# A four-layer gated network on one core: an earlier pair bias, earlier weights, and deeper product keys

**Profile.** How to read it: one execution, slowest core, us unless ns; L and a number is a source line. 1 busy time by engine, 2 the same in 40 slices (tenths; PEclk the granted TensorE clock), 3 DMA queues, 4 the chain that set the end, 5 groups by cost and what they waited for, 6 DMA issues and landing times.

```text
span 2472.9 us, 39357 instructions
## 1 busy us (share of the span) xinstructions
PE 2158.3 (87%) x15753; PEld 1564.9 (63%) x15753; DVE 1209.8 (49%) x2673; ACT 731.7 (30%) x1465; POOL 509.2 (21%) x737
## 2 busy tenths in 40 slices
PE   6898899776888799997698799998997999998887
PEld 3555788533445799994355245576875677775587
DVE  3564122243344322224556787767751454445576
ACT  3432111222121111112243333322223334332553
POOL 3222100252222400004421222220000000000365
PEclk9998899888899799998799899998998999999888
DMA  2003677310101429992110111174311000000000
GB/s 90 2 2 135 255 284 282 103 28 6 37 9 60 166 83 331 330 334 75 31 36 2 51 69 68 69 276 175 111 34 69 1 1 1 1 18 1 3 16 18
DMA packets 63997, 226.36 MB, mean 92 GB/s; under 512 B 13877, under 2 KB 38981, under 8 KB 48841
## 3 DMA queue, kind: packets, MB, share of 16 engines
q1 hardware_dynamic: 59208, 211.27, 24.1%
q0 software_dynamic: 4608, 12.59, 1.6%
HBM read 182.40 MB, written 41.43 MB: 91 GB/s over the span
## 4 chain that ended last, share of the span: by engine, by line
PE 76%; DVE 9%; issue 6%; POOL 5%; ACT 3%; DMA 2%; SPq 0%; DVEq 0%; POOLq 0%; ACTq 0%
PE bank L1214 13%; PE bank L1228 6%; PE bank L848 5%; PE bank L1725 5%; PE bank L1783 4%; PE bank L1672 4%; PE bank L472 4%; PE bank L449 3%; PE bank L137 3%; PE bank L405 3%; PE bank L906 2%; PE bank L916 2%; PE bank L841 2%; PE bank L2171 2%; PE bank L445 2%
## 5 line engine op out<-in xcount | busy, mean ns | idle before, releaser
L1214 PE MATMUL bank<-block_T,expert_w 128*128 128x128 f32 (+1 forms) x2352 | 280.5, 278 | 1.7 <-issue 1.6
L1214 PEld LDWEIGHTS bank<-block_T,expert_w 128*128 128x128 f32 (+1 forms) x2352 | 271.6, 189 | 14.8 <-issue 9.3
L1392 DVE TENSOR_TENSOR hidden<-silu,bank 128x256 f32<-128x256 f32 x202 | 78.7, 390 | 293.6 <-ACT silu L1282 293.6
L154 POOL TENSOR_SCALAR ln_var_eps<-ln_mean_var 128x1 f32<-128x1 f32 x128 | 31.5, 246 | 918.3 <-DVE ln_mean_var L149 917.9
L540 ACT ACTIVATE probsT<-bank 128x512 f32<-128x512 f32 x192 | 104.2, 595 | 364.6 <-PE bank L449 364.3
L1282 ACT ACTIVATE silu<-bank 128x256 f32<-128x256 f32 x202 | 72.4, 358 | 417.7 <-PE bank L1214 417.7
L588 DVE TENSOR_REDUCE row_max<-bank 128x4 bf16<-128x512 f32 x192 | 123.0, 682 | 121.2 <-PE bank L427 119.2
L182 DVE SCALAR_TENSOR_TENSOR x_residual<-bank,gates,x_residual 128x256 f32<-128x256 f32 x80 | 38.7, 484 | 269.7 <-PE bank L483 154.7
L1465 POOL DMA_INDIRECT gathered<-sorted_y,pos_int x48 | 48.4, 1008 | 492.0 <-DMA sorted_y<-block_out 480.3
L137 PE MATMUL bank<-identity,x_normed 128*128 128x128 f32 x256 | 56.0, 307 | 99.7 <-DVE x_normed L162 89.8
L1228 PE MATMUL bank<-expert_w,hidden 128*128 128x256 f32 (+1 forms) x588 | 141.6, 383 | 0.0
(11 more groups left out here) (281 smaller groups left out, 4162.1 us busy)
## 6 DMA issues: line engine op xcount, KB each, us to landing
expert_w<-in_L_experts SPq DMA_DIRECT2D x39, 1536.0 KB, 9.0
expert_w<-in_L_experts SPq DMA_DIRECT2D x23, 2176.0 KB, 9.1
combine_exp_rows<-slot_logits SPq DMA_DIRECT2D x16, 1024.0 KB, 3.8
expert_w<-in_expert_w SPq DMA_DIRECT2D x11, 1024.0 KB, 6.8
dispatch<-combine_exp_rows SPq DMA_DIRECT2D x10, 1024.0 KB, 4.8
block_rows<-sorted_x SPq DMA_DIRECT2D x62, 128.0 KB, 8.7
sorted_y<-block_out SPq DMA_DIRECT2D x62, 128.0 KB, 8.9
slot_logits<-combine_exp_rows SPq DMA_DIRECT2D x6, 1024.0 KB, 4.9
```

The source lines that it names most:

```text
L1214: mm = t.matmul(c.banks[o][0:m, at:at + P], w[:, col:col + m], x_in[:, k, :], start=k == 0, stop=k == KD - 1)
```

**Timings so far.**

- median of 3 runs: 2475.01 us (2474.53 to 2482.79)
- profiled execution: 2474.15 us, its span 2472.9 us
- busy: PE / PEld: 2158.3 us (87%) / 1564.9 us (63%)
- busy: DVE / ACT / POOL: 1209.8 us (49%) / 731.7 us (30%) / 509.2 us (21%)
- chain that ended last: PE 76%, DVE 9%, issue 6%, POOL 5%, ACT 3%, DMA 2%
- mean granted clock of PE: 0.934 of full speed
- attention of layer 1, 490 to 790 us: PE busy 234.97, POOL 102.18 of 300 us; granted clock 0.90
- combine part, 1700 to 1854 us: PE busy 145.22 of 154 us; DMA share 0.24
- border to the last attention, 1854 to 1880 us: PE busy 13.40 of 26 us; granted clock 0.67
- product keys, tile by tile, 2321 to 2473 us: PE busy 118.08, DVE 111.01, POOL 90.94 of 152 us; clock 0.84

**Reference program.**

```python
x = x + tanh(g_xattn[0]) * L0_xattn(layernorm(x), ctx, ctx)           # 16 heads of 16
x = x + tanh(g_ffn[0])   * L0_ffn(layernorm(x))                       # 8 experts, top 1
x = x + tanh(g_xattn[1]) * L1_xattn(layernorm(x), ctx, ctx, rel, keep)
x = x + tanh(g_ffn[1])   * L1_ffn(layernorm(x))                       # 8 experts, top 2, and a shared one
x = x + tanh(g_xattn[2]) * L2_xattn(layernorm(x), ctx, ctx)
x = x + tanh(g_ffn[2])   * L2_ffn(layernorm(x))                       # 64 experts x 32 slots, dispatch and combine
x = x + tanh(g_xattn[3]) * L3_xattn(layernorm(x), ctx, mask)          # 16 heads of 64
x = x + tanh(g_ffn[3])   * L3_ffn(layernorm(x))                       # product keys

# L1_xattn: the pair bias and mask are added to every head's scores
scores = (einsum('bhqd,bhkd->bhqk', Q, K) + rel) * scale
attn = softmax(where(keep, scores, -inf))

# L3_ffn: per token and head, scores against two sets of 32 keys
s0, s1 = einsum('bshq,kq->bshk', q0, k0), einsum('bshq,kq->bshk', q1, k1)
ts0, ti0 = top_k(s0, 4); ts1, ti1 = top_k(s1, 4)
w = softmax(ts0[..., :, None] + ts1[..., None, :])      # 16 products per head
out = sum over heads and products of  w * gelu(down[idx] . x) * up[idx]
```

**Change tried.** It has three parts. In layer 1's attention GpSimd calls `pool_pair` for the next tile at the head of each odd unit and not at its end. The four weights of the last attention are loaded by the combine part of layer 2, ahead of the combine weights of tile 5 and after the last expert matmul; the last attention object is built earlier for it, and its other engines begin after the last combine (`combined`) and no longer after the last transposed tile. In the product keys `dve_experts` and `dve_out` work on tiles one further back, `pe_out` too, and four banks of PSUM take turns where two did.

```diff
@@ SmallAttention.pool
         for u in range(units + 8):
+            if self.mask and u < units and u % 2 == 1 and u // 2 + 1 < B:
+                self.pool_pair(u // 2 + 1)
             for k in self.tail_steps(u):
                 self.tail.tail_pool(k, self.group, B)
...
             for x in self.behind[u]:
                 self.pool_project(x)
-            if self.mask and u < units and u % 2 == 1 and u // 2 + 1 < B:
-                self.pool_pair(u // 2 + 1)
@@ WideAttention
+    def sp_weights(self):
+        q, d = self.c.nc.sync, self.c.d
+        for dst, src in ((self.wk, d["L3_Wk"]), (self.wv, d["L3_Wv"]), (self.wq, d["L3_Wq"]), (self.wo, d["L3_Wo"])):
+            q.dma_start(dst, src).then_inc(*self.weights_loaded.up())
+
     def sp(self):
         c, q, d = self.c, self.c.nc.sync, self.c.d
         self.tail.attention_may_begin(q)
-        for dst, src in ((self.wk, d["L3_Wk"]), (self.wv, d["L3_Wv"]), (self.wq, d["L3_Wq"]), (self.wo, d["L3_Wo"])):
-            q.dma_start(dst, src).then_inc(*self.weights_loaded.up())
         q.dma_start(self.mask_row, d["mask_row"]).then_inc(*self.mask_loaded.up())
@@ Soft.sp
         for b in range(1, B):
+            if b == 5:
+                q.wait_ge(*self.expert_made.at(ST))
+                self.behind.sp_weights()
             self.sp_load_combine(b)
     def attention_may_begin(self, engine):
-        engine.wait_ge(*self.c.of_tile(self.c.xnT_ready, self.s + 1, B - 1))
+        engine.wait_ge(*self.combined.at(B))
@@ Peer.misc
-        i = c.turn_bank["peer", key] = 4 + self.misc_n % 2
+        i = c.turn_bank["peer", key] = 4 + self.misc_n % 4
@@ Peer.pe
-        for b in range(B + 2):
+        for b in range(B + 3):
             if b + 1 < B:
                 self.pe_scores(b + 1)
-            if b >= 2:
-                self.pe_out(b - 2)
+            if b >= 3:
+                self.pe_out(b - 3)
             if 1 <= b <= B:
                 self.pe_experts(b - 1)
@@ Peer.dve
-        for b in range(B + 2):
+        for b in range(B + 3):
             if b < B:
                 self.dve_choice(b)
-            if b >= 2:
-                self.dve_out(b - 2)
-            if 1 <= b <= B:
-                self.dve_experts(b - 1)
+            if b >= 3:
+                self.dve_out(b - 3)
+            if 2 <= b <= B + 1:
+                self.dve_experts(b - 2)
             if b < B:
                 self.dve_rest(b)
```

More of the change, by code:

```diff
@@ L2501, in program @@
     soft.begin(third)
+    peer = Peer(c)
+    last = WideAttention(c, 3, soft, peer, SBUF_END)
+    soft.behind = peer.front = last
     emit(soft)
[L2503 to L2506, removed]
+    emit(last)
     peer.begin()
```

**Estimate beforehand.** The prediction took the kernel to be bound, where the change acts, by three waits; -41 us (layer 1's attention), -11 us (border) and -18 us (product keys) summed to -70 us, giving 2405 us, 8 in 10 between 2388 and 2430.

**After the run.** Run time went down by 3.0%.

The changed kernel takes 2404.72 us (median of 4 runs, 2404.17 to 2405.36); beside it the kernel before took 2477.29 us (median of 4, 2474.53 to 2482.79). The ratio is 0.9699, with a 95% interval of 0.9687 to 0.9712: 72.6 us faster. The profiled executions differ by a little less, 2472.9 against 2404.1 us of span, 68.8 us, because the profiled run of before lay at the low end of its runs.

What follows compares the result with a forecast made beforehand.

Steps and rivals of the forecast that it cites:

- The mechanism in the attention: Layer 1's attention: TensorE waits five times about 8 us for GpSimd's bias, made only after waiting for and copying ScalarE's queries.
- The size in the attention: Layer 1's attention: five waits of about 8 us removed, 3 us of clock back, 2 us given up: -41 us.
- the clock, put at 3 us: Layer 1's attention: matmuls after the long waits ran at a lower granted clock; 3 us would come back.
- Two microseconds of new small waits: Layer 1's attention: 2 us given back for new small waits in the new order.
- The weights at the border: Border to the last attention: TensorE's 12.74 us wait for four weights goes, less 2 us for the mask: -11 us.
- I keep 2 us: Border to the last attention: the mask is still loaded only after the last combine, so 2 us of wait stay.
- The product keys: Product keys: one tile deeper removes VectorE's 29.4 us wait, less 5 us, 2 us and 4 us of costs: -18 us.
- the floor of a tile: Product keys: a tile without the wait for turned products lasts 7.86 us.
- that wait goes: Product keys: one tile deeper, VectorE's whole 29.4 us wait for the turned products disappears.
- a clock that stays low: Product keys: 4 us left as a cost for a granted clock that stays low.
- The slower side: Early bias delays GpSimd's other odd-unit duties; low-clock product matmuls bound each of the last 16 tiles; slower had chance 0.02.
- near 2490 us: Whole kernel: end time if both slowdowns, in odd units and last 16 tiles, together cost as much as all three gain.

**Why the time was predicted right, and its terms were not.**

The main cause of the 72.6 us is the order of GpSimd's work in layer 1's attention: with the pair bias put first in each odd unit, and nothing else changed, the kernel took 2427.63 us and not 2480.21, 52.6 us less, and in the trace that stage alone shrank from 318.9 to 267.6 us. The whole was forecast at 2405 us and measured at 2404.72 us. The three causes were named rightly, but all three terms were off, two too small by 10 and 2 us and one too large by 9 us. That the total came out to within a microsecond is luck, the more so as the forecast started from 2475 us and the kernel before took 2477.29 us beside the changed one.

- **The mechanism in the attention: right.** The claim was that TensorE waits five times some 8 us for a bias that GpSimd only makes after it has waited for ScalarE's queries and copied them. Before, TensorE idled from 582.34 to 590.56 us, while ScalarE's queries kept GpSimd until 585.00, the copy took 1.89 us, and the eight operations of the bias lasted until 590.50. After, the bias is ready before TensorE wants it, and its wait fell from 46.1 to 2.7 us. That the copies themselves aren't urgent was right too: they still come late, and TensorE doesn't wait for them there.
- **The size in the attention: 41 us forecast, 51 us measured.** The step that failed was the clock, put at 3 us. TensorE was busy 250.4 us in that stage before and 240.3 us after with the same matmuls, at a granted clock of 0.88 and 0.93. With GpSimd's order left as it was and TensorE merely kept busy in the five waits by transposes that no one reads, the stage shortened by 10.1 us. Two microseconds of new small waits had been put against the gain; the wait for the normed tiles did grow, from 15.7 to 17.9 us. With the bias wait's 43.4 us that makes -43.4 - 10.1 + 2.2 = -51.3 us, and the trace has -51.4.
- **The weights at the border: 11 us forecast, 13 us measured.** The step "I keep 2 us" for the mask was wrong by 2 us. The mask's tables are now ready at 1804.86 us and ScalarE has its first keys to keep at 1805.89 us, so all of the 12.74 us wait went. With the early weights alone the kernel took 13.1 us less (9 to 18 us), and the trace 12.7 us less at that place.
- **The product keys: 18 us forecast, 9 us measured in the trace.** The mechanism was right: inside the loop no wait for the products just made is left, and the floor of a tile is 7.86 us as forecast. The step that failed was "that wait goes", with its 29.4 us taken whole. Of these, 6.7 us (3.17 and 3.49) lay behind the last tile, in the tail, where no other tile is left to work on; there the wait only changed its name (8.50 us for the last tile but one's output) and the tail grew by 2.9 us, forecast at 2. So 22.8 us could go from the loop. From them 6.0 us went back to waits for the key weights (forecast 5) and 5.8 us to late key scores (forecast 4, as a clock that stays low): TensorE still idled up to 3.8 us before some tiles' products, at the lower clock those took 5.44 us or more and not 3.76, and the next scores stand behind them in its line. That gives -22.8 + 6.0 + 5.8 + 2.9 = -8.1 us, where the trace has -8.8. That the scores' lateness is the clock's was tested: with ten useless transposes ahead of each wait for products the last 12 tile periods all became 7.86 to 7.88 us, and 15 tiles took 120.8 us and not 125.1. Only the first late tile stayed, at 9.85 us, with its products still at the lower clock (6.78 us).
- **The slower side: partly there.** The forecast's strongest way to a slower kernel was low-clock products as the bound of the last 16 tiles. Five tiles did come late (8.71 to 9.87 us), by 6.3 us in all above 7.86 us each; for 4.3 us of that, in four tiles, the test with the transposes shows that the clock was the cause. The other tiles kept near the floor, but for the first, which took 8.58 us before too. Of TensorE's waits in the attention only that for the normed tiles grew by more than 0.1 us, by the 2.2 us above; whether the early bias held these tiles back isn't shown. The end "near 2490 us" doesn't follow from the prediction's own numbers: a cost as large as the gain would end at the 2475 us of the kernel before.

"TensorE: Matmul & The Clock Gate" in the Trainium skill, section "HAM oscillation — how this bites in real kernels", says that a kernel with a long wait in every round of its loop pays a cold restart in every round, and advises to arrange the loop so that the matmuls stay together. The traces agree on the first: behind each of the five old waits of 8.2 to 8.5 us the bias matmuls took 1.03 us and not 0.59 us. They add a cheap second way: matmuls that make nothing in a wait that can't be removed gave back 10.1 us and 4.3 us of stage time here.

**What to carry to other kernels.**

When an engine with a fixed order makes several things, put what another engine needs next ahead of what is needed a group later, above all where the latter first waits for a third engine. Price a wait of TensorE at more than its length: here the matmuls that followed added a quarter (10 us on 41). And check each term with its own run, since a right total can hide wrong terms that offset each other.

**What the runs showed that was not expected.**

- Extra work sped TensorE up twice: 300 transposes in all in layer 1's attention made the old kernel 11.9 us faster, and 160 transposes in the product keys brought the changed one from 2404.72 to 2399.85 us.
- In the product keys of the changed kernel a wait of 2.25 us left the next 32 product matmuls at 5.44 us, while behind another wait of the same length they took 3.81 us. The length of one wait alone didn't settle the clock, as this line of TensorE's timeline shows:

```profile
2304.51 3.81 PE L2177 MATMUL bank<-identity,xpert_weight_parts 128*128 128x128 f32 x32 [2.27 <-POOL xpert_weight_parts L2462]
```

- The clock also differs between executions where nothing was changed. In the profile of before all 64 query matmuls of the product keys ran at full clock (0.59 us each, 27.6 us in all), although TensorE had idled 4.28 and 2.59 us just ahead of them; in the changed kernel, and in the kernels with each part alone, the first few ran at the lower clock behind the same two waits (up to 1.06 us each, 29.1 us in all). This is the 1.5 us that the changed kernel seems to lose there. The kernel with the pair bias alone shows it too, and its order in that stage is that of before; why the profile of before escaped it stays open.
